# An image stored unpadded on chip, own edge weights for the outer patch columns, and an earlier weight sum

### Which function is being tuned?

```python
def _L0_tok_ref(x, conv_w, conv_b, gamma, beta, dense_w, dense_b):
    P, D = 16, 128
    # right, left, down, up: x moved by one pixel, zero at the image's edge
    xs = jnp.concatenate([x, *_shift4(x)], axis=-1)      # 3 -> 15 channels
    y = jax.lax.conv_general_dilated(xs, conv_w, window_strides=(P, P), padding='VALID',
                                     dimension_numbers=('NHWC', 'HWIO', 'NHWC')) + conv_b
    y = y.reshape(y.shape[0], -1, D)
    mu = jnp.mean(y, axis=-1, keepdims=True)
    var = jnp.mean(jnp.square(y - mu), axis=-1, keepdims=True)
    y = (y - mu) * jax.lax.rsqrt(var + 1e-3) * gamma + beta
    return y @ dense_w + dense_b

h = _L0_tok_ref(x, ...)
h = jnp.concatenate([h, txt], axis=1)                    # 49 + 32 tokens
h = h + attention(layernorm(h))
h = h + experts(layernorm(h))
```

### What was edited?

The image tile loses its zero columns at either side (`ROWLEN` 114 x 3 to 112 x 3), so both sides of an image load are one run a partition. The pixels beside an outer patch are then those of the neighbouring row; for the first and last patch column they are multiplied by weights that are zero there (`w_outer`). The four memsets of the borders go, one of `w_outer` and four loads join. Two loads of weights that need no zeroing are issued ahead of the wait, and VectorE sums the weights ahead of the second tile's gather.

```diff
--- before.py
+++ after.py
@@ -17,10 +17,10 @@
 TXT = 32
 N = PATCHES + TXT
 D = 128
-ROWLEN = (IMG + 2) * C
+ROWLEN = IMG * C
 TOK_EPS, LN_EPS = 1e-3, 1e-5
 
-W_LOADS = 6 + 8 + 5
+W_LOADS = 6 + 8 + 5 + 4
 ROW_LOADS = 8
 
 
@@ -73,6 +73,7 @@
         patch_T = [sb(f"patch_T{k}", [PART, 8, 128]) for k in range(2)]
         w_src = sb("w_src", [PART, 5, 6, D])
         w_edge = sb("w_edge", [97, 2, D])
+        w_outer = sb("w_outer", [97, 2, D])
         stats = sb("stats", [PART, 2, 6])
         moments = sb("moments", [PART, 2, 2])
         rstd = sb("rstd", [PART, 2])
@@ -97,6 +98,7 @@
         borders_zero = sem("borders_zero")
         image_in = [sem(f"image_in{k}") for k in range(2)]
         w_zero = sem("w_zero")
+        outer_zero = sem("outer_zero")
         w_in = sem("w_in")
         rows_in = sem("rows_in")
         w_sum = sem("w_sum")
@@ -146,7 +148,7 @@
                 pr = 4 * k + r
                 lo, hi = max(P * pr - 1, 0), min(P * pr + P + 1, IMG)
                 first = lo - (P * pr - 1)
-                queue.dma_start(image[k][B * r:B * r + B, first:first + hi - lo, C:C + IMG * C],
+                queue.dma_start(image[k][B * r:B * r + B, first:first + hi - lo, :],
                                 x[:, lo:hi, :, :].rearrange("b i j c -> b i (j c)")).then_inc(image_in[k], 16)
 
         @block.sync
@@ -154,7 +156,7 @@
             for n, coefficient in enumerate(coefficients):
                 sp.dma_start(coeff[:, n, :], coefficient).then_inc(coeff_in, 16)
             sp.dma_start(mix[:, :], adaptive.partition_broadcast(PART)).then_inc(adapt_in, 16)
-            sp.wait_ge(borders_zero, 6)
+            sp.wait_ge(borders_zero, 2)
             load_image(sp, 0)
             load_image(sp, 1)
 
@@ -183,11 +185,12 @@
         @block.scalar
         def _(act):
             w5 = conv_w.rearrange("i j (s c) d -> s j i (c d)", s=5)
+            for hf in range(2):
+                j0, mine = 8 * hf, slice(3 * hf, 3 * hf + 3)
+                act.dma_start(w_src[:, 0, mine, :], w5[0, j0:j0 + 8]).then_inc(w_in, 16)
             act.wait_ge(w_zero, 1)
             for hf in range(2):
                 j0, mine = 8 * hf, slice(3 * hf, 3 * hf + 3)
-
-                act.dma_start(w_src[:, 0, mine, :], w5[0, j0:j0 + 8]).then_inc(w_in, 16)
 
                 n, none = 8 - hf, 1 - hf
                 act.dma_start(w_src[0:16 * n, 1, mine, :], w5[1, j0 + 1:j0 + 1 + n]).then_inc(w_in, 16)
@@ -201,6 +204,11 @@
             act.dma_start(w_edge[0:48, 1, :], conv_w[0, :, 9:12, :].rearrange("j c d -> c j d")).then_inc(w_in, 16)
             act.dma_start(w_edge[48:96, 1, :], conv_w[15, :, 12:15, :].rearrange("j c d -> c j d")).then_inc(w_in, 16)
 
+            act.wait_ge(outer_zero, 1)
+            act.dma_start(w_outer[48:96, 0, :], conv_w[:, 15, 6:9, :].rearrange("i c d -> c i d")).then_inc(w_in, 16)
+            act.dma_start(w_outer[0:48, 1, :], conv_w[:, 0, 3:6, :].rearrange("i c d -> c i d")).then_inc(w_in, 16)
+            for side in range(2):
+                act.dma_start(w_outer[96:97, side, :], conv_b.rearrange("(o d) -> o d", o=1)).then_inc(w_in, 16)
             act.dma_start(w_edge[96:97, 0, :], conv_b.rearrange("(o d) -> o d", o=1)).then_inc(w_in, 16)
             act.dma_start(dense_b_row[:, :], dense_b.partition_broadcast(PART)).then_inc(small_in, 16)
             act.dma_start(dense_sb[:, :], dense_w).then_inc(small_in, 16)
@@ -259,11 +267,11 @@
                     pool.wait_ge(patch_read, 2 * pc + k - 1)
                 nk = TILE_PARTS[k]
                 rows = image[k][0:nk, :, :].rearrange("p i f -> p (i f)")
-                inner = rows[:, bass.ds(pc * (P * C) + ROWLEN + C, 1)]
+                inner = rows[:, bass.ds(pc * (P * C) + ROWLEN, 1)]
                 nc.gpsimd.tensor_copy(
                     patch[k][0:nk, 0:PIXELS_HALF].rearrange("p (c j i) -> p c j i", c=C, i=P),
                     strided(inner, [[1, C], [C, 8], [ROWLEN, P]])).then_inc(patch_ok, 1)
-                beside = rows[:, bass.ds(pc * (P * C) + ROWLEN, 1)]
+                beside = rows[:, bass.ds(pc * (P * C) + ROWLEN - C, 1)]
                 nc.gpsimd.tensor_copy(
                     patch[k][0:nk, SIDES:ENDS].rearrange("p (s c i) -> p s c i", s=2, c=C),
                     strided(beside, [[(P + 1) * C, 2], [1, C], [ROWLEN, P]])).then_inc(patch_ok, 1)
@@ -328,6 +336,8 @@
                     if m == 4:
                         pe.wait_ge(right_half, 2 * t + 2)
                     w = w_src[:, 0, m, :] if m < 6 else w_edge[0:(97 if m == 6 else 96), m - 6, :]
+                    if m == 6 and isinstance(pc, int) and pc in (0, G - 1):
+                        w = w_outer[:, 0 if pc == 0 else 1, :]
                     kk = 97 if m == 6 else KT[m]
                     last = pe.matmul(ps_y[k][0:nk, 0:D], patch_T[k][0:kk, m, 0:nk], w,
                                      start=(m == 0), stop=(m == 7))
@@ -396,11 +406,9 @@
         @block.vector
         def _(dve):
 
-            for k in range(2):
-                nc.vector.memset(image[k][:, 1:P + 1, 0:C], 0.0).then_inc(borders_zero, 1)
-                nc.vector.memset(image[k][:, 1:P + 1, ROWLEN - C:ROWLEN], 0.0).then_inc(borders_zero, 1)
             nc.vector.memset(image[0][0:B, 0, :], 0.0).then_inc(borders_zero, 1)
             nc.vector.memset(image[1][2 * B:3 * B, P + 1, :], 0.0).then_inc(borders_zero, 1)
+            nc.vector.memset(w_outer[:, :, :], 0.0).then_inc(outer_zero, 1)
             nc.vector.memset(w_src[:, 1:5, :, :], 0.0).then_inc(w_zero, 1)
             for k in range(2):
                 nc.vector.memset(patch_T[k][96:97, 6, :], 1.0).then_inc(ones_ok, 1)
@@ -412,11 +420,11 @@
 
                 nk = TILE_PARTS[k]
                 rows = image[k][0:nk, :, :].rearrange("p i f -> p (i f)")
-                inner = rows[:, bass.ds(pc * (P * C) + ROWLEN + C + 8 * C, 1)]
+                inner = rows[:, bass.ds(pc * (P * C) + ROWLEN + 8 * C, 1)]
                 nc.vector.tensor_copy(
                     patch[k][0:nk, PIXELS_HALF:2 * PIXELS_HALF].rearrange("p (c j i) -> p c j i", c=C, i=P),
                     strided(inner, [[1, C], [C, 8], [ROWLEN, P]])).then_inc(rest_ok, 1)
-                ends = rows[:, bass.ds(pc * (P * C) + C, 1)]
+                ends = rows[:, bass.ds(pc * (P * C), 1)]
                 nc.vector.tensor_copy(
                     patch[k][0:nk, ENDS:KCOLS].rearrange("p (r c j) -> p r c j", r=2, c=C),
                     strided(ends, [[(P + 1) * ROWLEN, 2], [1, C], [C, P]])).then_inc(rest_ok, 1)
@@ -456,13 +464,6 @@
                                             ALU.mult).then_inc(q_squared, 1)
             dve.wait_ge(pow_ok, steps)
             nc.vector.tensor_reduce(resp[:, 0:N], powers[:, :, :], AX.X, ALU.add).then_inc(resp_rows, 1)
-            dve.wait_ge(image_in[1], 16 * TILE_ROWS[1])
-            gather_rest(0, 1)
-            second_half(0, 0)
-            gather_rest(1, 0)
-            second_half(0, 1)
-            gather_rest(1, 1)
-
             dve.wait_ge(w_in, 16 * W_LOADS)
             dve.wait_ge(rows_in, 16 * ROW_LOADS)
             for s in range(1, 5):
@@ -470,6 +471,12 @@
                     dve.wait_ge(w_sum, s - 1)
                 nc.vector.tensor_tensor(w_src[:, 0, :, :], w_src[:, 0, :, :], w_src[:, s, :, :],
                                         ALU.add).then_inc(w_sum, 1)
+            dve.wait_ge(image_in[1], 16 * TILE_ROWS[1])
+            gather_rest(0, 1)
+            second_half(0, 0)
+            gather_rest(1, 0)
+            second_half(0, 1)
+            gather_rest(1, 1)
 
             def moment(pc, k):
```

### Where does the old version spend its time?

The page is one execution under the profiler, slowest core; times in us unless marked ns, Lnnn a source line. Parts: engine busy times, 40 slices in busy tenths (PEclk is TensorE's granted clock), DMA queues, the critical chain, the costliest instruction groups (busy, mean ns, idle before and its releaser), DMA issues. The chain is left out here.

```text
span 736.6 us, 16667 instructions
## 1 busy us (share of the span) xinstructions
PE 438.9 (60%) x3468; PEld 376.2 (51%) x3469; DVE 459.0 (62%) x1445; ACT 280.4 (38%) x792; POOL 392.2 (53%) x464
## 2 busy tenths in 40 slices
PE   0119940699999998243332222108999999999200
PEld 0019940487878887232222212107888888888200
DVE  2257846767666775898665565105777777767266
ACT  0012310355555553242222211005777777767100
POOL 2033516322333332427777777753777777767455
PEclk9999985599999999555555555557999999999755
DMA  8930017444444410961111111112333333322066
GB/s 157 180 84 9 19 37 201 132 138 137 133 129 132 123 36 1 154 96 31 34 33 32 34 34 32 34 27 68 88 85 97 95 90 89 94 58 52 21 170 170
DMA packets 89548, 61.96 MB, mean 84 GB/s; under 512 B 23507, under 2 KB 82732, under 8 KB 89517
## 3 DMA queue, kind: packets, MB, share of 16 engines
q1 hardware_dynamic: 71257, 46.05, 26.6%
q0 software_dynamic: 11008, 11.15, 5.5%
q10 hardware_dynamic: 7252, 4.39, 2.7%
HBM read 44.25 MB, written 21.37 MB: 89 GB/s over the span
## 5 line engine op out<-in xcount | busy, mean ns | idle before, releaser
L1667 POOL DMA_INDIRECT expert_results<-y_e,place_e x144 | 140.0, 972 | 55.6 <-issue 35.7
L1226 POOL DMA_INDIRECT expert_slots<-rows,slot x128 | 126.5, 988 | 54.2 <-issue 38.4
L1715 PE MATMUL ps_ey<-w_sb,hidT_e 128*128 x576 | 98.9, 295 | 6.8 <-issue 2.4
L779 POOL TENSOR_TENSOR prob<-prob,top 81x648 f32<-81x648 f32 x32 | 40.5, 1266 | 107.7 <-DVE top L942 107.7
L1705 PE MATMUL ps_eh<-xT_e,w_now 128*128 128x128 f32 x576 | 95.8, 290 | 0.7 <-ACT w_now L1739 0.7
L1715 PEld LDWEIGHTS ps_ey<-w_sb,hidT_e 128*128 128x128 f32 x576 | 76.9, 194 | 15.7 <-issue 12.4
L1705 PEld LDWEIGHTS ps_eh<-xT_e,w_now 128*128 128x128 f32 x576 | 77.9, 196 | 4.9 <-ACT w_now L1739 1.2
L1761 DVE TENSOR_SCALAR b_now<-b_T 128x2 f32 x144 | 32.6, 227 | 57.0 <-ACT b_T L1723 32.7
L1739 ACT COPY w_now<-w_sb 128x256 f32 x144 | 58.3, 405 | 14.7 <-PE ps_eh L1705 12.0
L1770 DVE TENSOR_SCALAR hidT_e<-ps_eh,b_now 128x128 f32<-128x128 f32 x144 | 50.5, 351 | 11.3 <-PE ps_eh L1705 6.6
L1734 ACT COPY xT_e<-ps_ex 128x128 f32<-128x128 f32 x144 | 38.2, 265 | 38.5 <-PE ps_ex L1699 33.4
(11 more groups left out here) (231 smaller groups left out, 987.7 us busy)
## 6 DMA issues: line engine op xcount, KB each, us to landing
x_e<-expert_slots SPq DMA_DIRECT2D x144, 65.0 KB
w_sb<-in_L_ffn_W_dram SPq DMA_DIRECT2D x8, 1024.0 KB, 8.1
expert_slots<-blank SPq DMA_DIRECT2D x1, 4225.0 KB, 25.9
image<-in_x_dram SPq DMA_DIRECT2D x5, 756.0 KB, 27.3
hankel<-impulse_response SPq DMA_DIRECT2D x8, 410.1 KB
parts<-expert_results SPq DMA_DIRECT2D x16, 162.0 KB
parts<-expert_results ACTq DMA_DIRECT2D x16, 162.0 KB
expert_results<-y_e,place_e POOLq DMA_INDIRECT x144
```

The lines of the kernel that those rows point to most:

```text
L779: nc.gpsimd.tensor_tensor(prob[u][:, :, :], prob[u][:, :, :], top[u][:, :].unsqueeze(2).to_broadcast([N, HEADS, N]), ALU.subtract).then_in ...
L1226: nc.gpsimd.indirect_dma_start(out=slots_dram, out_offset=bass.IndirectOffsetOnAxis(ap=slot[u][:, k, b:b + 1], axis=0), in_=rows[u][:, b, ...
L1667: nc.gpsimd.indirect_dma_start(out=results_dram, out_offset=bass.IndirectOffsetOnAxis(ap=place[u][:, 0:1], axis=0), in_=y[u][:, :], in_off ...
L1715: mm = pe.matmul(ps_y[v][:, 0:D], hidT[v][:, half, :], w2[:, D * half:D * half + D], start=(half == 0), stop=(half == 1))
```

### What were the times without the change?

| | |
|---|---|
| time, median of 3 | 739.57 us (739.42 to 743.89) |
| profiled execution | 738.39 us, span 736.6 us |
| granted TensorE clock, mean | 0.793 |
| PE / DVE / ACT / POOL busy | 60% / 62% / 38% / 53% |
| DMA | 61.96 MB, mean 84 GB/s, 89548 packets, 82732 of them under 2 KB |
| image loads | 7, median 27.3 us from issue to landing for the larger five |
| first patch gather, second image tile's gather | 31.53 us, 47.22 us |
| first convolution | 56.90 us |

### What was expected?

The prediction took the opening 57 us to be bound by image and weights sharing 16 DMA engines, so the transfer rate decides. Sum: 739.6 - 9 (faster image loads) + 2.5 (new loads, later weights) = about 733 us, range 723 to 742.

### Did it help?

The edit saved 0.63% of the run time.

The changed kernel takes 736.21 us (median of 20 runs, 730.98 to 742.1) beside 739.81 us (736.38 to 744.28, 20 runs). The ratio is 0.9937, 95% interval 0.9913 to 0.9961: 0.6% faster, some 4.7 us. The ratio compares the means and leaves out one execution that fell in a slower state (742.1 us); the medians of all executions differ by 3.6 us.

The account below looks back on a forecast made before the run.

Parts of the forecast that it names:

- the move gains only if the weights land clearly before the image: VectorE's 4.97 us of weight sums ahead of the second gather: nothing gained if both land together, a cost if weights come later.
- the 2 to 3 us: Given back in the first stage by the four new loads and by weights landing after the image.
- The strongest way to the other side: Long image runs hold the DMA engines, weights land 5 us or more later, VectorE waits before its gathers: 745 us; slower 0.08.
- a third faster with long runs: 9 us less: Image loads, some 28 of the 45 us by bytes, estimated a third faster as contiguous runs: 9 us less.
- 9 less 2.5 us: The forecast's sum: 9 us from faster image loads, less 2.5 us for new loads and later weights.
- The cost of the four new loads: Four small loads join the weight semaphore, costed by one like them that took 1.46 us to issue; within the 2 to 3 us.
- The gathers keep their shapes: Gathers of the image tiles ahead of the first convolution stay as they were, 0.94 us each on VectorE.
- the time stays at 740 if the rate does not depend on run length: Case for the image loads: if run length does not affect the transfer rate at all, the total remains 740 us.
- The loop is unchanged: The loop behind the opening loads, gathers and sums was taken as unchanged by the edit; no gain was set for it.
- Later stages should only shift: Stages behind the first one begin after it and should only move along with it.

### Why was the prediction right in direction, and which of its steps failed?

The forecast was 733 us; 736.2 us were measured, on the side forecast, with the size smaller. The sum came this near by luck: its largest term, 9 us from a faster transfer, rests on a rate that the runs do not show.

**The main cause of the measured gain is the unpadded image.** With the layout alone undone the kernel took 737.6 us and its ratio to the kernel before was 0.999 (0.996 to 1.0021); with the whole change it is 0.9937. In the traces the layout takes 5.7 us off the tokenizer: the attention stage begins at 102.00 us with it and at 107.74 us without. Of that the weights are in 2.5 us sooner (46.42 against 48.88 us), the sums take 1.4 us less (3.93 against 5.32 us, GpSimd being idle beside them), and from the first convolution to the last token 1.6 us less pass (43.70 against 45.31 us), where each of VectorE's large gathers takes 0.14 us less.

**What cuts the gain down is the other part of the change, the earlier sum.** With the sums put back behind the gathers and all else kept the kernel took 727.94 us (four runs), ratio 0.9877, and the attention stage began at 98.50 instead of 102.00 us. The prediction said that the move gains only if the weights land clearly before the image, and costs if they land later. That was the right rule: the weights landed 7.7 us behind the second image tile (46.42 against 38.75 us), and VectorE waited 13.56 us for them with its gathers undone. But the 2 to 3 us set for this and for four more loads together were too few; the order alone cost 3.5 us. Padded, where image and weights arrive together, the same order with the same new loads was almost neutral: the attention stage at 107.74 us against 107.30 us before. The strongest way to the other side, weights 5 us or more later than before, did not come: they landed 1.2 us sooner. Its other half did, VectorE waiting for them ahead of its gathers.

**The step that failed is "a third faster with long runs: 9 us less".** No row stood behind the third. The working does not come out either: image loads of 5.33 MB out of the 7.46 MB that moved by 48 us are 32 of the 45 us, not 28, and a rate a third higher would take 7 us off 28, not 9. The image did land 8.5 us sooner, but not by rate. With the image loads held back behind the weights, and one tile behind the other in one kernel, runs of 24 KB moved at 216 GB/s and rows of 1344 bytes at 200 GB/s (means of six windows of 2 us each): 8%, and over each tile as a whole no difference, 165 GB/s both. In the whole change the rate from 10 to 20 us went from 198 to 207 GB/s. The bytes of image and weights share the same engines, so an image that is sooner at nearly the same rate makes the weights relatively later: ScalarE's eight row loads took 28.89 us to issue instead of 10.50 us, and the last weight was in at 46.42 us instead of 47.59 us. With the image held back, the weights alone were in by 22.5 us. What the first convolution waits for moved by 1.2 us, not by 9 less 2.5 us. The Trainium skill, page "DMA: Bandwidth & Descriptors", section "Queues, rings and completion order", states that each DMA engine takes turns between the queues and drains a whole packet before it switches. The trace agrees in the direction: with runs of 24 KB in SyncE's queue the other queue falls behind; no run here shows the turns themselves.

**The layout is worth some 9 us where the order lets it, for other reasons.** With the unpadded image and the new loads, but the sums still behind the gathers, the attention stage began 8.8 us sooner than before (98.50 against 107.30 us). In those two traces 6.5 us lie ahead of the first convolution: the last wait ends 0.8 us sooner (46.40 against 47.22 us), the 4.6 us of gathers fall into the wait for the weights and out of the path, and the sums take 1.0 us less. The other 2.3 us lie behind it. That the forecast had a like figure is luck.

**The cost of the four new loads was put by their issue time.** Taken off ScalarE's queue they gave 0.6 us at the landing (45.81 against 46.42 us) and 0.3 us at the next stage, not the 2.3 us of their issue. Moving all nine small loads to SyncE's queue, or splitting six of them there, left the last landing at 47.64 and 46.23 us. What sets 46 us within the weight loads stays open: from 38 us on the DMA share is only 0.38, so the engines are idle for much of the time, but whether a few of them carry the rest is not shown, and spreading the small loads did not end it.

**"The gathers keep their shapes" was right, and the conclusion that they keep their times wrong:** 944 to 800 ns on VectorE at the median, back to 944 ns when only the layout was undone. For this reason too "the time stays at 740 if the rate does not depend on run length" does not hold: a layout can gain without any rate.

**"The loop is unchanged" missed the larger half of the stage's gain.** Of the 5.3 us by which the attention stage began sooner, 2.2 us lie ahead of the first convolution and 3.1 us behind it, from there to the last token (46.82 against 43.70 us). Two things are in that. TensorE's first 12 matmuls took 2.90 us before and 1.96 us after. The rest, once they are taken off, took 43.92 us before, 43.50 us with only the padding put back, and 41.74 us after; in four other kernels with the unpadded image it was 41.73 to 41.77 us. So 1.8 us of the loop go with the layout. The time of the 12 matmuls does not go with the order: before, TensorE idled 4.64 us ahead of them, and with the sums late again, 5.65 us idle ahead of the last transposes, they took 2.73 us; but with all nine small loads on SyncE's queue and six of them split, where TensorE had the same work and the same gap of 0.2 us as after, they took 2.75 us. The granted clock reads 1.00 in all of these stretches, its upper level, so the durations tell this and the clock row does not. The Trainium skill, page "TensorE: Matmul & The Clock Gate", Part 1, states that the array works at half rate out of idleness and at the full rate after sustained work. The durations agree in kind, 242 ns for a matmul at first and about half of that later in the loop, and show that the instant of the change is not the same from one execution to the next.

**"Later stages should only shift" held roughly for the totals (3.6 us by the medians, 4.7 us by the ratio, of 5.3 us) and not for the two profiled executions.** The attention stage began 5.3 us sooner, the stage behind it (its gate weights are issued) only 0.8 us sooner. In between the granted clock was at its lower level, 0.50. TensorE's transposes and products restarted at 133.79 us before and at 128.23 us after, and the clock rose back to 1.00 between 145 and 146 us before and between 147 and 148 us after: some 8 us more at the lower clock stand beside the 4.5 us of the gain that are gone there; no run separates the two. Windows of TensorE in the kernel before, and below it in the kernel after (busy us and instructions, granted clock, DMA share, GB/s):

```profile
142.00:144.00 2.00, 2.00 (x5) 0.50 0.00 0
144.00:146.00 2.00, 2.00 (x21) 0.73 0.00 0
146.00:148.00 2.00, 2.00 (x23) 1.00 0.00 0
```

```profile
144.00:146.00 2.00, 2.00 (x8) 0.50 0.00 0
146.00:148.00 2.00, 2.00 (x14) 0.54 0.00 0
148.00:150.00 2.00, 2.00 (x28) 1.00 0.00 0
```

The mean granted clock differs from execution to execution: among the 20 after, the three at 0.794 took 730.98 to 732.71 us, and those at 0.783 took 736.36 us and more. That spread of some 5 us is as large as the whole effect; the traced pair alone, 738.39 us before and 739.88 us after, would have shown no gain.

### What carries over to other kernels?

Before a load is made faster, ask what else shares the engines and which of the transfers the first consumer waits for: at nearly the same rate a load only moves ahead of another. A layout on chip is also paid or gained at every later read of it: here 1.8 us in the loop. When arrivals change their order, put the work in front of each wait to match it, here the gathers ahead of the sums: that was worth 3.5 us. Compare stages by their milestones when the clock makes the totals spread as far as the effect.

### What did the runs show of the hardware that was not expected?

- A copy that gathers 384 elements a partition from an image with a row pitch of 1368 bytes, first element 12 bytes in, takes 944 ns on VectorE and 977 ns on GpSimd; with a pitch of 1344 bytes and no offset 800 and 840 ns. Pitch and offset were changed together, so which of them does it is not shown.
- A sum of 128x768 f32 takes 957 ns on VectorE while GpSimd is idle, and up to 1944 ns (before) and 1624 ns (padded again) while GpSimd gathers. The first is close to the sum of the two instructions, 957 and 977 ns.
- Packets of 24 KB moved only 8% faster into the image tiles than packets of 1344 bytes, 216 against 200 GB/s in windows of steady flow, and no faster over a whole tile (165 GB/s both). One execution shows this.
- Behind the image loads, four small loads of 48 partitions (24 KB, three groups of 16 rows each) were issued in 0.7 to 0.93 us each, and the fifth held the queue's issue for 18.82 us; with each of the six as three loads of 16 partitions all passed without a hold-up (issued by 17.6 us).
